# One pass over the edge groups per message layer, with destination rows stacked by GpSimd

### What does this kernel compute?

```python
h = maximum(layernorm(x), 0) @ W_enc.T + b_enc                   # 6250 x 128
for l in range(2):
    m = concatenate([h[row], h[col]], axis=-1)                    # 206250 edges
    m = relu(m @ msg_W1[l].T + msg_b1[l])
    m = m @ msg_W2[l].T + msg_b2[l]
    agg = segment_sum(m, col, num_segments=6250)
    h = layer_norm(h + concatenate([h, agg], -1) @ upd_W[l].T + upd_b[l], ln_g[l], ln_b[l])
x = x + h @ W_out.T + b_out
# then three layers: h = agg(h) @ Wl.T + bl + h @ Wr.T, relu between them, and x = x + h
```

### What does the change do?

Each layer makes one pass: a visit of a destination tile has all 13 groups, and the two node sums of a tile (groups 0 to 5, groups 6 to 12) keep their two PSUM banks. The slot lists are four single buffers (3, 3, 3 and 4 groups), where they were 2 x 2 buffers; three of them and `stack_in` now lie in the arena behind the stage's buffers, the fourth in table b's region. `rows_stacked` is gone: both tables are stored row-major in HBM, chunk by chunk, during the stage; `stack_in` gets a tile's destination rows by three DMAs, once in a visit, and GpSimd copies it into the two halves of `cur`.

```diff
-HALVES = [list(range(0, 6)), list(range(6, KS))]
+HALF = 6
+CHUNKS = [(0, 3), (3, 3), (6, 3), (9, 4)]
-SLOT = [0, 1, 2, 0, 1, 2, 3]
+SLOT = [0, 1, 2] * (SPARE // 3) + [3]
-LEAD = 8
+LEAD = KS + 1
...
-        curS = carve([128, 2, VISIT[1], RG], BF16)
-        carve = carver(tabf[:, half:2 * half], half)
-        slist = [[carve([128, 2, 4 * RG * CELL], BF16) for _ in range(2)] for _ in range(2)]
+        curS = carve([128, KS, RG], BF16)
+        carve = carver(arena[:, STAGE_WORDS:], arena_words - STAGE_WORDS)
+        slist = [carve([128, 2, n * RG * CELL], BF16) for _, n in CHUNKS[:-1]]
+        stack_in = carve([96, RG, D], BF16)
+        slist.append(carver(tabf[:, half:2 * half], half)([128, 2, CHUNKS[-1][1] * RG * CELL], BF16))
...
         def cells_sp(sp, l):
-            for c in range(NB_LOOPS):
-                sp.wait_ge(s_tE, STAGE0[EDGE[l]] + (c + 1) * TB)
-                if l or c:
-                    sp.wait_ge(f_stack, 64 * (NB_LOOPS * l + c))
-                for g in range(RG):
-                    n = min(GW, P - g * GW)
-                    sp.dma_start(stack_dram[c * TB:(c + 1) * TB, :, 0:n, g, :].rearrange("t p i d -> i (t p) d"),
-                                 TAB[g * GW:g * GW + n, 1, c * TB:(c + 1) * TB].rearrange("i t p d -> i (t p) d")).then_inc(f_stack, 16)
...
-            for h in range(2):
...
+            def lists(c, at, free):
+                sp.wait_ge(f_toN, free)
+                g0, n = CHUNKS[c]
+                for a, rows in ((0, 128), (1, 96)):
+                    sp.dma_start(slist[c][0:rows, a], slots_dram[at, a, g0:g0 + n, :].rearrange("o k e -> o (k e)").to_broadcast([rows, n * RG * CELL])
+                                 ).then_inc(f_list[c], 16)
+            def stack(start, free):
+                sp.wait_ge(f_cur[1], free)
+                by_part = table_dram[1][start, :].rearrange("(g i) (p d) -> p i g d", g=RG, p=PARTS)
+                for p in range(PARTS):
+                    sp.dma_start(stack_in[p * GW:(p + 1) * GW], by_part[p]).then_inc(f_stack, 16)
+            def store(c):
+                sp.wait_ge(s_tE, STAGE0[EDGE[l]] + (c + 1) * TB)
+                at = slice(c * TB, (c + 1) * TB)
+                for n in (1, 0):
+                    for a, b in ((0, WIDE), (WIDE, P)):
+                        sp.dma_start(table_dram[n][0:N].rearrange("(t p) d -> p t d", p=P)[a:b, at, :],
+                                     TAB[a:b, n, at].rearrange("p t c d -> p t (c d)")).then_inc(f_rows, 16)
             for u in range(2):
                 sp.wait_ge(o_store[u], 16 + 16 * (NT // 2 + 2 * u))
+            for c in range(len(CHUNKS) - 1):
+                lists(c, slice(1, 2), visit_base(l, 3))
+            for c in range(NB_LOOPS - 1):
+                store(c)
+            sp.wait_ge(f_rows, 64 * (NB_LOOPS * (l + 1) - 1))
+            lists(len(CHUNKS) - 1, slice(1, 2), visit_base(l, 3))
+            stack(slice(0, RG * GW), 1 + l * NT)
+            store(NB_LOOPS - 1)
+            def visit(i, t):
+                stack(bass.ds(t * P + P, RG * GW), t + (1 + l * NT + 1))
+                for c, (g0, n) in enumerate(CHUNKS):
+                    lists(c, bass.ds(t + 2, 1), visit_done(t, l, g0 + n - 1, 3))
...
         def cells_pool(pool, l):
...
+            def own_rows(h, loaded, free):
+                hold(pool, "pool", f_stack, loaded)
+                hold(pool, "pool", f_gat, free)
+                pool.tensor_copy(cur[:, h], stack_in).then_inc(f_cur[h], 1)
...
+            own_slots(slice(0, 1), 0, visit_base(l, 1))
+            own_rows(0, 16 * PARTS * (l * (NT + 1) + 1), visit_base(l, 2))
+            hold(pool, "pool", f_rows, 64 * NB_LOOPS * (l + 1))
+            with pool.Fori(0, NT) as i:
+                own_slots(bass.ds(i, 1), 1, visit_done(i, l, -1, 1))
+                own_rows(1, i * (16 * PARTS) + 16 * PARTS * (l * (NT + 1) + 1), visit_done(i, l, -1, 2))
+                far_rows(i)
+                own_slots(bass.ds(i + 1, 1), 0, visit_done(i, l, HALF - 1, 1))
+                own_rows(0, i * (16 * PARTS) + 16 * PARTS * (l * (NT + 1) + 2), visit_done(i, l, HALF - 1, 2))
...
         def cells_pe(pe, l):
-            for h in range(2):
...
+            pe.wait_ge(f_msg, visit_base(l))
+            for pos in range(2):
+                gather(0, pos)
+            with pe.Fori(0, NT) as i:
+                for pos in range(KS):
+                    gather(i, pos + 2)
+                    scatter(i, pos)
```

More of the change, by code:

```diff
@@ L63 @@
 FULL = NT // 4
-VISIT = [len(ks) for ks in HALVES]
-SLOT = [0, 1, 2, 0, 1, 2, 3]
+SLOT = [0, 1, 2] * (SPARE // 3) + [3]
 CELL_RING = 4
-LEAD = 8
+LEAD = KS + 1
 PAY = 30
@@ L132, in sem @@
             return ctx.enter_context(nc.semaphore(name))
-        table_dram = [nc.dram_tensor(f"table_{n}", [N, ROW], BF16, kind="Internal").ap() for n in "ab"]
+        table_dram = [nc.dram_tensor(f"table_{n}", [N + (RG * GW - P if n == "b" else 0), ROW], BF16, kind="Internal").ap() for n in "ab"]
         sums_dram = [nc.dram_tensor(f"sums_{u}", [N + P, W], F32, kind="Internal").ap() for u in range(2)]
@@ L142, in build @@
         regroup_dram = nc.dram_tensor("slots_regrouped", [128, 2, RG, NT * KS], BF16, kind="Internal").ap()
-        stack_dram = nc.dram_tensor("rows_stacked", [NT, PARTS, GW, RG, D], BF16, kind="Internal").ap()
         Hf = sb("Hf", [128, (NT + 1) * D])
@@ L420, in build @@
         o_flag = sem("sort_flag_ready")
[L421 to L425, removed]
+        f_rows = sem("cells_table_rows_stored")
+        f_stack = sem("cells_tile_rows_loaded")
+        f_list = [sem(f"cells_slot_list_loaded{c}") for c in range(len(CHUNKS))]
+        f_cur = [sem(f"cells_tile_rows_copied{n}") for n in range(2)]
+        f_own = [sem(f"cells_tile_slots_copied{n}") for n in range(2)]
         f_one = sem("cells_count_column_set")
@@ L831, in part_sums, with visit_base, visit_done, before_visit @@
             return psA[u][0:P, p * D:p * D + width].rearrange("p (o d) -> p o d", o=1)
[L833 to L854, removed]
+        def visit_base(l, extra=0):
+            return LEAD + l * (NT * KS + extra)
+        def visit_done(i, l, pos, extra=0):
+            return i * KS + (visit_base(l, extra) + pos + 1)
+        def before_visit(i, l, pos, extra=0):
+            at = pos % KS
+            return visit_done(i, l, pos - (4 if at < 3 else 3 if at < SPARE else KS), extra)
+        def half_of(at):
+            return 0 if at < HALF else 1
         def part_sums(u, p, width):
@@ L869, in cells_sp @@
             for u in range(2):
                 sp.wait_ge(o_store[u], 16 + 16 * (NT // 2 + 2 * u))
-            sp.wait_ge(f_stack, 64 * NB_LOOPS * (l + 1))
-            for h in range(2):
[L874 to L906, removed]
@@ L908, in cells_pool @@
+            first = (NB_LOOPS - 1) * TB - 2
+            with sp.Fori(0, first) as i:
+                visit(i, i)
+            sp.wait_ge(f_rows, 64 * NB_LOOPS * (l + 1))
+            with sp.Fori(first, NT - 1) as i:
+                visit(i, i)
+            stack(slice((NT - 1) * P, (NT - 1) * P + RG * GW), (l + 1) * NT + 1)
+            lists(0, slice(NT, NT + 1), visit_done(NT - 1, l, 2, 3))
         def cells_pool(pool, l):
@@ L941, in cells_pe @@
-        def cells_pe(pe, l):
[L942 to L967, removed]
-                                pe.matmul(psCell[b][q:q + GW, g * D:(g + 1) * D], fr, rows, start=g == 0 and p == 0, stop=False,
-                                          tile_position=(0, q), skip_group_check=True)
@@ new lines, in own_slots @@
+            def own_slots(tile, h, free):
+                hold(pool, "pool", f_toE, free)
+                k0, k1 = (0, HALF) if h == 0 else (HALF, KS)
+                pool.tensor_copy(curS[:, k0:k1, :], to_slots[:, :, tile, k0:k1].rearrange("p g o k -> p (o k) g")).then_inc(f_own[h], 1)
+            def own_rows(h, loaded, free):
+                hold(pool, "pool", f_stack, loaded)
+                hold(pool, "pool", f_gat, free)
+                pool.tensor_copy(cur[:, h], stack_in).then_inc(f_cur[h], 1)
@@ new lines, in far_rows @@
+            def far_rows(i):
+                pool.tensor_copy(ovcur[:, 0:1], ovidx[:, bass.ds(i, 1)]).then_inc(f_ovi, 1)
+                hold(pool, "pool", f_ovi, i + (l * NT + 1))
+                pool.indirect_dma_start(ovrows.rearrange("p c d -> p (c d)"), None, table_dram[0],
+                                        bass.IndirectOffsetOnAxis(ap=ovcur[:, 0:1], axis=0)).then_inc(f_over, 16)
+            own_slots(slice(0, 1), 0, visit_base(l, 1))
+            own_rows(0, 16 * PARTS * (l * (NT + 1) + 1), visit_base(l, 2))
@@ new lines, in cells_pe, with gather @@
+        def cells_pe(pe, l):
+            def gather(i, pos):
+                at, tile = pos % KS, pos // KS
+                if at in (0, HALF):
+                    h = half_of(at)
+                    pe.wait_ge(f_cur[h], i + (l * (NT + 1 - h) + tile + 1 + h))
+                pe.wait_ge(f_toN, visit_done(i, l, pos, 3))
```

(165 more changed lines are left out.)

### What did one profiled run look like?

One profiled execution on the slowest core, in us unless ns is written; L12 is line 12 of the kernel. 1 busy time (PEld: TensorE's weight loads), 2 busy tenths in 40 slices (PEclk: granted clock), 3 DMA queues, 4 the chain that ended last, 5 costly groups with the idle time before them and its releaser, 6 DMA issues.

```text
span 4379.3 us, 283020 instructions
## 1 busy us (share of the span) xinstructions
PE 3696.7 (84%) x110515; PEld 3225.2 (74%) x110515; DVE 3146.4 (72%) x10135; ACT 1946.9 (44%) x3725; POOL 719.7 (16%) x1709
## 2 busy tenths in 40 slices
PE   2777777679989999559998999956999998998997
PEld 1555555368878999428887888845888888997997
DVE  6999997756666666866665666688888875556555
ACT  0222222434444444334443444424666665555554
POOL 0111112100001111110000111122333331112111
PEclk9778777589999999759999999977999999999999
DMA  3000000167777777027776877703444438995894
GB/s 58 5 6 5 5 6 16 43 183 212 214 209 199 218 218 210 0 71 206 214 219 191 217 214 216 199 1 109 148 148 149 148 111 239 273 275 149 273 274 124
DMA packets 483680, 654.03 MB, mean 149 GB/s; under 512 B 147732, under 2 KB 324093, under 8 KB 483610
## 3 DMA queue, kind: packets, MB, share of 16 engines
q1 hardware_dynamic: 448741, 622.54, 49.2%
q0 software_dynamic: 9600, 19.68, 2.7%
q10 hardware_dynamic: 25269, 10.99, 1.0%
HBM read 537.51 MB, written 115.47 MB: 149 GB/s over the span
## 4 chain that ended last, share of the span: by engine, by line
PE 62%; DVE 15%; issue 10%; DMA 10%; DVEq 1%; ACT 1%; SPq 1%; ACTq 0%; POOLq 0%; POOL 0%
PE psum L968 19%; PE psum L1170 13%; PE psum L1157 9%; PE psum L972 6%; PE psum L986 6%; PE psum L1137 3%; DMA arena<-rows_stacked 3%; DMA rows_stacked<-tabf 3%; PE psum L1374 2%; DMA arena<-table_a,ovcur 2%; DVE arena L746 1%; DVE AGGf L739 1%; DVE Hf L1483 1%; PE psum L1145 1%; DVE AGGf L744 1%
## 5 line engine op out<-in xcount | busy, mean ns | idle before, releaser
L968 PE MATMUL psum<-tabf,arena 125*32 125x128 bf16 x60384 | 1396.1, 220 | 158.2 <-DMA arena<-rows_stacked 104.1
L968 PEld LDWEIGHTS psum<-tabf,arena 125*32 125x32 bf16 x60384 | 1211.7, 97 | 282.3 <-issue 190.3
L972 PE MATMUL psum<-arena 96*32 96x128 bf16 x20928 | 1256.6, 222 | 4.9 <-issue 4.9
L1006 ACT ACTIVATE arena<-psum 128x512 f32<-128x512 f32 x1300 | 778.8, 599 | 990.6 <-PE psum L972 990.6
L1022 DVE TENSOR_SCALAR arena<-tabf,row 125x512 bf16<-125x512 bf16 x1312 | 465.4, 355 | 587.3 <-PE psum L972 531.2
L972 PEld LDWEIGHTS psum<-arena 96*32 96x32 bf16 x20928 | 702.7, 96 | 9.0 <-issue 3.0
L1170 PE MATMUL psum<-tabr,cellr 125*125 125x256 f32 x5000 | 616.8, 283 | 35.3 <-DVE tabr L1613 34.4
L1170 PEld LDWEIGHTS psum<-tabr,cellr 125*125 125x125 f32 x5000 | 599.7, 187 | 36.5 <-issue 34.8
L986 PE MATMUL psum<-arena 128*32 128x129 f32 x10400 | 557.6, 278 | 3.4 <-issue 3.4
L1157 PE MATMUL psum<-tabf,arena 125*125 125x384 bf16 x2500 | 512.0, 327 | 0.0
L1088 ACT CAST cellr<-arena 125x630 fp32r<-125x630 bf16 x500 | 360.0, 720 | 257.1 <-PE psum L1170 226.1
(11 more groups left out here) (203 smaller groups left out, 4785.8 us busy)
## 6 DMA issues: line engine op xcount, KB each, us to landing
arena<-cells_kept SPq DMA_DIRECT2D x500, 315.0 KB, 4.0
tabf<-slots_turned SPq DMA_DIRECT2D x408, 384.0 KB, 5.2
tabf<-slots_turned SPq DMA_DIRECT2D x306, 288.0 KB, 5.0
cells_kept<-arena SPq DMA_DIRECT2D x625, 126.0 KB, 1.7
tabf<-slots_turned SPq DMA_DIRECT2D x102, 512.0 KB, 4.8
arena<-rows_stacked SPq DMA_DIRECT2D x404, 96.0 KB, 3.5
table_a<-tabf SPq DMA_DIRECT2D x50, 187.5 KB
rows_of_h<-Hf ACTq DMA_DIRECT2D x15, 560.0 KB
```

Source lines behind the costliest of these rows:

```text
L968: pe.matmul(psCell[b][q:q + GW, g * D:(g + 1) * D], fr, rows, start=g == 0 and p == 0, stop=False, tile_position=(0, q), skip_group_check= ...
L972: m = pe.matmul(psCell[b][q:q + GW, g * D:(g + 1) * D], toB[:, b, g * CELL + q:g * CELL + q + GW], cur[:, part_of(at), g, :], start=g == 0 ...
L1006: act.activation(msgs[:, SLOT[pos], :, 0:D], psCell[SLOT[pos]].rearrange("p (c d) -> p c d", d=D), ACT.Relu).then_inc(f_msg, 1)
```

### What were the times without the change?

| | |
|---|---|
| time, median of 3 (lowest to highest) | 4383.58 us (4383.46 to 4394.16) |
| profiled execution: own time, span | 4381.05 us, 4379.3 us |
| PE busy / PEld busy | 3696.7 us (84%) / 3225.2 us (74%) |
| DVE, ACT, POOL busy | 3146.4, 1946.9, 719.7 us |
| mean granted TensorE clock | 0.912 of full speed |
| gather L968, destination rows L972, sums L986 (PE busy) | 1396.1, 1256.6, 557.6 us |
| the chain that ended last | PE 62%, DVE 15%, issue 10%, DMA 10% |
| of it: DMA arena<-rows_stacked, DMA rows_stacked<-tabf | 3%, 3% |

### What was predicted before the run?

TensorE was taken to bound the message layers, with DMA ending the waits between passes and ahead of the first. Two layers at 20 us within and 20 us ahead give 80 us saved: 4303 us, range 4280 to 4345.

### Did it help?

Change in run time: +47.5%.

| | before | after |
|---|---|---|
| time, median | 4386.48 us (8 runs, 4383.08 to 4396.56) | 6472.99 us (8 runs, 6458.33 to 6480.79) |
| span of the profiled execution | 4379.3 us | 6469.5 us |
| mean granted TensorE clock | 0.912 | 0.828 |

The ratio is 1.4746, 95% interval 1.4724 to 1.4767: 2,087 us slower, where 80 us faster had been forecast.

What follows compares the result with a forecast made beforehand.

Steps and rivals of the forecast that it cites:

- The matmuls stay, 828 us at 55.8 per us: TensorE in a message layer: the 46,200 matmuls remain and keep the second pass's rate, 828 us of the 857.
- a slow start behind the gap between its passes: Old layer 0, second pass: 20 us hold 605 matmuls instead of 1,116, part of 29 us of losses.
- One pass removes the gap and the waits for stacked rows, 20 us a layer: Within a layer: one pass ends the gap, GpSimd's copies hide loads behind half a visit; about 20 us a layer back.
- The start of a layer, 20 us: Ahead of a layer: lists and first rows load before the stage ends, leaving one 3 us copy; some 20 us saved.
- The 4 us that I gave for the last store: First visit of a layer: the last store holds up the copy for group 6, costing 4 us.
- The added GpSimd copies are off the path, about 1 us each: GpSimd: two copies of 96 x 512 per 17 us visit, about 1 us each, with 8 us of slack.
- The rival that I named: Each visit: copies hold VectorE up, or lists or stack load run late; 1.2 us more gives about 4425 us; slower 0.08.
- the 8% for slower: Whole kernel: the chance of 0.08 given to a slower time, beside 0.87 faster and 0.05 within 0.3%.

Runs made afterwards that it cites:

- experiment 2: The changed kernel with TensorE gathering two of the three parts of the source rows, all loads and copies kept: 3875.54 us, 0.884 of the kernel before.

### Why was the prediction wrong?

**The main cause.** The loop over destination tiles on TensorE went from bodies of 890 and 1,016 instructions (six and seven groups) to one of 1,894 (thirteen groups), and a body of that length is loaded again in every turn. With TensorE's loop alone changed, the old kernel with two tiles in a body (1,777 and 2,030 instructions) took 6564.2 us instead of 4390.17, with 957 instruction packets of 16 KB instead of 30; the change itself took 6472.99 us with 910. A visit costs 9.0 packets at one every 4.3 us, 38.9 us, where the matmuls need 16 to 17 at the old rate. That the new supply of rows and lists was not the cause is shown by the changed kernel with the third part of its source rows left out (1,486 instructions): with that supply in place it took 3875.54 us, with 24 packets.

**How the loss divides.** From 1500 to 1700 us the changed kernel gets through 4,679 matmuls, which take 84 us at the old 55.8 per us. Of the other 116 us, 90 are idle time of TensorE (109.9 of 200 us busy) and the rest, about 26, slower matmuls: 23.5 ns of busy time for each instead of 17.4, with the granted clock at 0.79 instead of 0.99. The 0.79 is a mean over stretches that differ: behind a stop of 3.78 us, 8 us of matmuls had a granted clock of 0.50, and others 4 us later had 1.00. Where a shorter loop body stayed loaded (two parts, 1000 to 1200 us), the granted clock was 1.00.

**"The matmuls stay, 828 us at 55.8 per us": this is the step that failed.** I counted the matmuls and took their rate over from the short loops of before. The rate belonged to a loop that was not loaded again (no instruction packet came from 1340 to 1720 us); the changed kernel ran at 23.4 per us. The diff showed that the body became the sum of two, and the page before had the line of instruction packets (30 in the whole execution, when 221,030 matmuls and weight loads ran, so loops were not being reloaded). I weighed neither. The old kernel even showed the price once. I counted a slow start behind the gap between its passes, 605 matmuls in 20 us, as a loss that one pass removes. From 1285 to 1340 us TensorE sat there for 11.2 us with nothing to wait for, and from 1300 to 1340 us five instruction packets came, the first load of the second loop (waits of the matmuls, and the queue):

```profile
PE psum L968 <- issue: 9.4, 4, 4.7
PE psum L972 <- issue: 1.8, 1, 1.8
q8 instruction: 5, 0.08, 0.9%
```

One pass needs such a load too, once in a layer: with the body of 1,486 instructions TensorE sat for 11.6 us with nothing to wait for in the first 50 us of layer 0.

**How long a body stays.** The edge as measured: bodies of 890, 1,016 and 1,486 instructions were not reloaded (24 to 30 packets in an execution; none from 1340 to 1720 us of the kernel before and from 1000 to 1470 us of the changed one with two parts), 1,670 stayed in one layer and 1,673 were partly reloaded in the other, 1,777 and more were reloaded. Why the edge lies there no run shows. Nor does a run show the 5.8 blocks that experiment 2 was expected to have in its body; its first load brought six packets (865 to 900 us), for 1,678 instructions with the two gathers ahead of the loop. The loading was not hidden behind the matmuls: in the first layer of the changed kernel one packet came for every 103 of them (46,200 and 449), which take 1.8 us at the 55.8 per us of before, and the next packet came after 4.3 us.

**"One pass removes the gap and the waits for stacked rows, 20 us a layer": right in kind where the body fits, and there too small.** With the body short enough (third part of the source rows left out for seven of thirteen groups) the first message layer ran at 60.2 matmuls per us, busy for 399.4 of 400 us, against 53.9 and 55.8 per us in the old passes with all their matmuls. With the third part left out everywhere in both forms, the new form took 3875.54 us and the old 4301.14; there the old form waited for stacked rows in its first pass and for the spare rows of the indirect DMA in its second, a wait that the forecast did not have. (With all the matmuls, TensorE's weight loads waited for those rows for 2.0 us in 200.) For the full work, which was not run in a body that fits, 46,200 matmuls at 60.2 per us would be 767 us a layer instead of 857, an estimate from those rows.

**"The start of a layer, 20 us": held.** The first gather of layer 0 began 24.4 us earlier (868.55 instead of 892.97 us), behind a GpSimd copy of 0.62 us. TensorE's wait ahead of the first gather fell from 30.6 to 5.2 us in layer 0 and from 31.5 to 5.3 us in layer 1. The 4 us that I gave for the last store, which would hold up the copy for group 6 of the first visit, did not show with the shorter body: with 1,486 instructions in the body, the matmuls of the layer waited up to 920 us for one GpSimd copy (5.2 us, ahead of the first gather) and for nothing else that the profile shows.

**"The added GpSimd copies are off the path, about 1 us each": held.** A copy of 96 x 512 took 613 ns on average, less than the 1 us. The rival that I named, that these copies, the single list buffers or the single stack load hold TensorE up, did not happen: with the shorter body and all of these in place TensorE was busy for 199.3 of 200 us, in visits of 12.2 us. The rivals in the forecast were all waits for rows, lists and copies; the range of 4280 to 4345 us and the 8% for slower had no term for the program itself.

### What carries over to other kernels?

Before two loops are merged or one is unrolled, count the instructions of the longest body on the busiest engine, weight loads, waits and register operations included, and compare it with bodies that are known to stay loaded; the number of instruction packets on the page of the kernel before says whether they do. Here a body of 1,486 TensorE instructions stayed loaded, bodies of 1,670 and 1,673 went either way, and one of 1,777 more than doubled the time of its loop (904 us for the first pass of a layer, before 407). A body that fits still pays its first load, about 11 us of TensorE here. "Issue" on the chain in pieces of 1 to 6 us, together with hundreds of instruction packets, was the mark of it here; "issue" alone is not: the kernel before has 10% of its chain in it, with 30 packets.

### What did the runs show of the hardware that was not expected?

- The price rose steeply within a few hundred instructions: after its first load a body of 1,486 cost no packet in a turn (12.2 us for 720 matmuls), one of 1,673 cost 5.5 packets (26.6 us for 812), and 1,777 cost 8.9 packets and 36.2 us where the two old visits took about 16.
- A turn of a body that did not stay brought in more than its own length, as estimated from the first loads before: 9.0 packets for 7.4 to 8.3 packets' worth in the changed kernel, 8.9 for 7.0 to 7.8 and 10.0 for 8.0 to 8.9 with two tiles in a body, one every 4.1 to 4.3 us. Why it is more was not tried.
- Within one execution the same work ran at 60.2 matmuls per us in one layer and at 29.5 in the other, whose body has three instructions more and lies in another place of the program; which of the two decides was not tried.
- TensorE stayed busy for 199.3 of 200 us while the 16 DMA engines were reported at a busy share of 1.01 (259 GB/s).
